# Halved wide sums and two-row statistics in a two-layer graph network with layer norms

## The diff under test

Each wide sum of a pair (128x8x128) is issued as two sums of 128x4x128, and the statistics of a half follow its sum. One `bn_stats` takes two rows: its input is viewed with the two rows as the inner dimension, so that elements alternate between row t and row t + 1, and the instruction's separate results for even and odd elements are the results of the two rows. The combination of even and odd halves falls away, in the first stage and in the second layer, and the chain has fewer links.

```diff
+        def row_stats(dest, at, z, t):
+            return nc.vector.bn_stats(dest[:, at + t:at + t + 2, :].rearrange("p t c -> p (t c)"), z[:, t:t + 2, :].rearrange("p t d -> p d t"))
...
-            def first_sum(k):
-                v.wait_ge(sN_x[k % NX], 32 * (k // NX + 1))
-                nc.vector.tensor_tensor(nx[k % NX], nx[k % NX], plain_h[:, :].unsqueeze(1).to_broadcast([P, PT, D]),
-                                        ALU.add).then_inc(sN["z1"], 1)
+            def first_sum(k, w):
+                if w == 0:
+                    v.wait_ge(sN_x[k % NX], 32 * (k // NX + 1))
+                half = nx[k % NX][:, w * GT:(w + 1) * GT, :]
+                nc.vector.tensor_tensor(half, half, plain_h[:, :].unsqueeze(1).to_broadcast([P, GT, D]), ALU.add).then_inc(sN["z1"], 1)
 
             def first_stat(k, at, t):
-                if t == 0:
-                    v.wait_ge(sN["z1"], k + 1)
-                ins = nc.vector.bn_stats(st_b[:, FIRST + at * PT + t, :], nx[k % NX][:, t, :])
-                if t == PT - 1:
+                if t % GT == 0:
+                    v.wait_ge(sN["z1"], 2 * k + t // GT + 1)
+                ins = row_stats(st_b, FIRST + at * PT, nx[k % NX], t)
+                if t == PT - 2:
                     ins.then_inc(s_stat, 1)
                     stats_done[0] += 1
...
-            def second_sum(k):
-                v.wait_ge(sN["h"], 2 * (k + 1))
-                nc.vector.tensor_tensor(nh[k % NH], nx[k % NX], nh[k % NH], ALU.add).then_inc(sN["z2"], 1)
+            def second_sum(k, w):
+                v.wait_ge(sN["h"], 2 * k + w + 1)
+                half = nh[k % NH][:, w * GT:(w + 1) * GT, :]
+                nc.vector.tensor_tensor(half, nx[k % NX][:, w * GT:(w + 1) * GT, :], half, ALU.add).then_inc(sN["z2"], 1)
 
             def second_stat(k, at, t):
-                if t == 0:
-                    v.wait_ge(sN["z2"], k + 1)
-                ins = nc.vector.bn_stats(st_b[:, SECOND + at * PT + t, :], nh[k % NH][:, t, :])
-                if t == PT - 1:
+                if t % GT == 0:
+                    v.wait_ge(sN["z2"], 2 * k + t // GT + 1)
+                ins = row_stats(st_b, SECOND + at * PT, nh[k % NH], t)
+                if t == PT - 2:
                     ins.then_inc(s_stat, 1)
                     stats_done[0] += 1
...
                 if t == 0:
                     v.wait_ge(sB["z"], g + 1)
-                ins = nc.vector.bn_stats(st_b[:, t, :], bxd[:, g % NXD, t, :])
-                if t == GT - 1:
+                ins = row_stats(st_b, 0, bxd[:, g % NXD, :, :], t)
+                if t == GT - 2:
...
-                rstd, st, tmp = rstd_b[q][:, lo:hi], st_b[:, lo:hi, :], tmp_b
+                rstd, st, tmp = rstd_b[q][:, lo:hi], st_b[:, lo:hi, :], tmp_b[:, lo:hi]
                 v.wait_ge(s_stat, stats_done[0])
-                nc.vector.tensor_tensor(tmp[:, 0, lo:hi], st[:, :, 1], st[:, :, 4], ALU.add)
-                nc.vector.tensor_tensor(tmp[:, 1, lo:hi], st[:, :, 1], st[:, :, 4], ALU.subtract)
-                chain.link(nc.vector.tensor_tensor(tmp[:, 2, lo:hi], st[:, :, 2], st[:, :, 5], ALU.add), beside, 0)
-                nc.vector.tensor_scalar(mean_b[:, lo:hi], tmp[:, 0, lo:hi], 0.5, None, ALU.mult)
-                chain.link(nc.vector.scalar_tensor_tensor(tmp[:, 3, lo:hi], tmp[:, 1, lo:hi], D / 4.0, tmp[:, 1, lo:hi], ALU.mult, ALU.mult), beside, 1)
-                chain.link(nc.vector.tensor_tensor(tmp[:, 3, lo:hi], tmp[:, 3, lo:hi], tmp[:, 2, lo:hi], ALU.add), beside, 2)
-                chain.link(nc.vector.tensor_scalar(var_b[:, lo:hi], tmp[:, 3, lo:hi], 1.0 / D, EPS, ALU.mult, ALU.add), beside, 3)
+                chain.link(nc.vector.tensor_scalar(var_b[:, lo:hi], st[:, :, 2], 1.0 / D, EPS, ALU.mult, ALU.add), beside, 0)
+                nc.vector.tensor_scalar(mean_b[:, lo:hi], st[:, :, 1], -1.0, None, ALU.mult)
...
-                inv_sqrt(chain, rstd, var_b[:, lo:hi], mhalf_b[:, lo:hi], tmp[:, 0, lo:hi], beside, 4)
+                inv_sqrt(chain, rstd, var_b[:, lo:hi], mhalf_b[:, lo:hi], tmp, beside, 1)
...
                     chain.link(nc.vector.tensor_tensor(rstd_b[q][:, 0:GT], rstd_b[q][:, 0:GT], settled[:, g * GT:(g + 1) * GT],
-                                                       ALU.mult), beside, 14)
+                                                       ALU.mult), beside, 11)
                 else:
-                    beside(14)
-                nc.vector.scalar_tensor_tensor(shift_b[q][:, lo:hi], mean_b[:, lo:hi], -1.0, rstd, ALU.mult, ALU.mult).then_inc(s_norm, 1)
+                    beside(11)
+                nc.vector.tensor_tensor(shift_b[q][:, lo:hi], mean_b[:, lo:hi], rstd, ALU.mult).then_inc(s_norm, 1)
...
-                    if i == 6 and now:
-                        first_sum(now[0])
-                    if 7 <= i < 7 + PT:
-                        if now:
-                            first_stat(now[0], 0, i - 7)
-                        elif i < 7 + GT and 0 <= g - 2 < G:
-                            statistic_b(g - 2, i - 7)
+                    if i in (6, 9) and now:
+                        first_sum(now[0], (i - 6) // 3)
+                    if i in (7, 8, 10, 11) and now:
+                        first_stat(now[0], 0, 2 * (i - 7) if i < 9 else 2 * (i - 8))
+                    if i in ((7, 8) if not now else (11,)) and 0 <= g - 2 < G:
+                        for t in (2 * (i - 7),) if not now else range(0, GT, 2):
+                            statistic_b(g - 2, t)
...
-                if 0 <= g - 2 < G and now:
-                    for t in range(GT):
-                        statistic_b(g - 2, t)
                 for k in now[1:]:
-                    first_sum(k)
-                    for t in range(PT):
-                        first_stat(k, 1, t)
+                    for w in range(2):
+                        first_sum(k, w)
+                        for t in range(w * GT, (w + 1) * GT, 2):
+                            first_stat(k, 1, t)
                 if 0 <= g < G:
                     edge_weights(g)
                     select_b(g)
                 for a, k in enumerate(late):
-                    second_sum(k)
-                    for t in range(PT):
-                        second_stat(k, a, t)
+                    for w in range(2):
+                        second_sum(k, w)
+                        for t in range(w * GT, (w + 1) * GT, 2):
+                            second_stat(k, a, t)
...
-                for t in range(n):
-                    ins = nc.vector.bn_stats(nm.st[:, at + t, :], z[:, t, :])
+                for t in range(0, n, 2):
+                    ins = row_stats(nm.st, at, z, t)
...
-            def sums(nm, lo, hi, beside=lambda i: None):
-
-
-                tmp, st = nm.tmp, nm.st
-                nc.vector.tensor_tensor(tmp[:, 0, lo:hi], st[:, lo:hi, 1], st[:, lo:hi, 4], ALU.add)
-                nc.vector.tensor_tensor(tmp[:, 1, lo:hi], st[:, lo:hi, 1], st[:, lo:hi, 4], ALU.subtract)
-                chain.link(nc.vector.tensor_tensor(tmp[:, 2, lo:hi], st[:, lo:hi, 2], st[:, lo:hi, 5], ALU.add), beside, 0)
-                nc.vector.tensor_scalar(nm.mean[:, lo:hi], tmp[:, 0, lo:hi], 0.5, None, ALU.mult)
-                chain.link(nc.vector.scalar_tensor_tensor(tmp[:, 3, lo:hi], tmp[:, 1, lo:hi], D / 4.0, tmp[:, 1, lo:hi], ALU.mult, ALU.mult), beside, 1)
-                chain.link(nc.vector.tensor_tensor(tmp[:, 3, lo:hi], tmp[:, 3, lo:hi], tmp[:, 2, lo:hi], ALU.add), beside, 2)
-                chain.link(nc.vector.tensor_scalar(nm.var[:, lo:hi], tmp[:, 3, lo:hi], 1.0 / D, EPS, ALU.mult, ALU.add), beside, 3)
-                inv_sqrt(chain, nm.rstd[:, lo:hi], nm.var[:, lo:hi], nm.mhalf[:, lo:hi], tmp[:, 0, lo:hi], beside, 4)
+            def sums(nm, lo, hi):
+                chain.link(nc.vector.tensor_scalar(nm.var[:, lo:hi], nm.st[:, lo:hi, 2], 1.0 / D, EPS, ALU.mult, ALU.add))
+                inv_sqrt(chain, nm.rstd[:, lo:hi], nm.var[:, lo:hi], nm.mhalf[:, lo:hi], nm.tmp[:, lo:hi])
...
-                nc.vector.scalar_tensor_tensor(shift_d[b % 2][:, :], norm_d.mean[:, :], -1.0, norm_d.rstd[:, :],
+                nc.vector.scalar_tensor_tensor(shift_d[b % 2][:, :], norm_d.st[:, :, 1], -1.0, norm_d.rstd[:, :],
                                                ALU.mult, ALU.mult).then_inc(sD["norm"], 1)
```

More of the change, by code:

```diff
@@ L171, in gnn_kernel @@
         FIRST, SECOND = GT, GT + 2 * PT
-        st_b = sb("st_b", [P, NC, 6])
-        tmp_b = sb("tmp_b", [P, 4, NC])
+        st_b = sb("st_b", [P, NC, 3])
+        tmp_b = sb("tmp_b", [P, NC])
         mean_b, var_b, mhalf_b = (sb(n, [P, NC]) for n in ("mean_b", "var_b", "mhalf_b"))
@@ L216, in __init__ @@
             def __init__(self, name, n):
-                self.st = sb(name + "_st", [P, n, 6])
-                self.tmp = sb(name + "_tmp", [P, 4, n])
-                self.mean, self.var, self.mhalf = (sb(name + t, [P, n]) for t in ("_mean", "_var", "_mhalf"))
+                self.st = sb(name + "_st", [P, n, 3])
```

(23 more changed lines are left out.)

## The computation

```python
def _layernorm(x, axis=-1, eps=1e-05):
    m = jnp.mean(x, axis=axis, keepdims=True)
    v = jnp.var(x, axis=axis, keepdims=True)
    return (x - m) / jnp.sqrt(v + eps)
...
x = _layernorm(x + _L0_gnn_ref(x, deg_isqrt[:, None], W, b, src, dst), axis=-1)
x = _layernorm(x + _L1_gnn_ref(x, edge_index, edge_attr_64, ...), axis=-1)
```

## Where the time went without the edit

| what | value |
|---|---|
| time, median of 3 | 1418.37 us |
| the profiled execution's own time | 1416.62 us |
| its span | 1414.9 us |
| busy over the span: PE, DVE, ACT, POOL | 69%, 79%, 51%, 73% |
| mean granted TensorE clock | 0.814 of full speed |
| `bn_stats` on first sums (L409), x392 | 109.2 us busy, 284 ns each |
| first sums (L403), x49 | 59.6 us busy, 1217 ns each |
| gathers of target rows (L1204), x200 | 219.6 us busy, 1098 ns each, 61.0 us idle before them, 60.6 of it issue |
| single gathers between 563.3 and 566.7 us | 0.94 to 0.95 us each |

### One profiled run, no edit

One profiled execution on the slowest core, in us unless ns is written; L12 is line 12 of the kernel. 1 busy time (PEld: TensorE's weight loads), 2 busy tenths in 40 slices (PEclk: granted clock), 3 DMA queues, 4 the chain that ended last, 5 costly groups with the idle time before them and its releaser, 6 DMA issues. The chain is left out here.

```text
span 1414.9 us, 22141 instructions
## 1 busy us (share of the span) xinstructions
PE 970.5 (69%) x5915; PEld 779.6 (55%) x5915; DVE 1124.3 (79%) x4820; ACT 715.6 (51%) x1633; POOL 1035.0 (73%) x1011
## 2 busy tenths in 40 slices
PE   4474421457655656666656435999999999999991
PEld 1121421456645645655545334787878878787870
DVE  9999723789999999999999662777777787778772
ACT  0000542768978988969969521234343434343341
POOL 6777777777777777777777746367777777777745
PEclk8566665667878777778868656999999999999995
DMA  5533367777778778787887726455554545454520
GB/s 139 147 103 102 100 183 235 216 242 231 235 243 252 229 240 253 235 258 232 248 255 205 198 52 181 129 155 167 155 168 153 174 149 178 149 175 152 166 73 30
DMA packets 224170, 254.34 MB, mean 180 GB/s; under 512 B 33314, under 2 KB 138623, under 8 KB 224046
## 3 DMA queue, kind: packets, MB, share of 16 engines
q1 hardware_dynamic: 192046, 203.24, 46.2%
q0 software_dynamic: 32000, 49.69, 12.8%
HBM read 164.59 MB, written 91.23 MB: 181 GB/s over the span
## 5 line engine op out<-in xcount | busy, mean ns | idle before, releaser
L1204 POOL DMA_INDIRECT room<-in_x_dram,idx_dst x200 | 219.6, 1098 | 61.0 <-issue 60.6
L1204 POOL DMA_INDIRECT room<-x_tab,idx_x x200 | 192.2, 961 | 97.7 <-issue 59.1
L1204 POOL DMA_INDIRECT tabs<-node_tab,idx_src x200 | 218.0, 1090 | 61.0 <-issue 58.8
L1251 POOL DMA_INDIRECT out_dram<-room,idx_out x200 | 198.9, 995 | 86.3 <-issue 60.2
L703 ACT ACTIVATE room<-room,shift_b,rstd_b 128x128 f32<-128x128 f32 x392 | 155.9, 482 | 200.1 <-DVE shift_b L541 200.0
L1204 POOL DMA_INDIRECT room<-in_x_dram,idx_src x200 | 203.7, 1019 | 68.4 <-issue 60.7
L815 PE MATMUL bank<-ident,room 128*128 128x128 f32 x800 | 146.0, 338 | 120.0 <-ACT room L703 91.1
L908 PE MATMUL bank<-room 128*128 128x128 f32 x400 | 85.4, 381 | 180.4 <-issue 174.3
L815 PEld LDWEIGHTS bank<-ident,room 128*128 128x128 f32 x800 | 122.2, 178 | 129.7 <-ACT room L703 92.7
L908 PEld LDWEIGHTS bank<-room 128*128 128x128 f32 x400 | 73.6, 275 | 189.6 <-issue 184.6
L725 ACT ACTIVATE room<-room,shift_b,rstd_b 128x128 f32<-128x128 f32 x392 | 155.6, 485 | 0.0
(11 more groups left out here) (216 smaller groups left out, 2565.1 us busy)
## 6 DMA issues: line engine op xcount, KB each, us to landing
x_tab<-room SPq DMA_DIRECT2D x147, 256.0 KB, 5.6
room<-key_rows SPq DMA_DIRECT2D x100, 256.0 KB, 5.8
room<-first_rows SPq DMA_DIRECT2D x100, 256.0 KB, 6.0
room<-in_x_dram SPq DMA_DIRECT2D x97, 256.0 KB, 4.4
out_dram<-room SPq DMA_DIRECT2D x97, 256.0 KB, 2.9
src_feat<-room SPq DMA_DIRECT2D x50, 256.0 KB, 2.4
room<-src_feat SPq DMA_DIRECT2D x50, 256.0 KB, 6.4
room<-x_tab SPq DMA_DIRECT2D x50, 256.0 KB, 2.8
```

Of the source, the lines that this page charges most:

```text
L1204: nc.gpsimd.indirect_dma_start(dest, None, table, bass.IndirectOffsetOnAxis(ap=idx[:, at:at + 1], axis=0)).then_inc(s_done, 16)
L1251: nc.gpsimd.indirect_dma_start(out[:, :], bass.IndirectOffsetOnAxis(ap=idx_out[:, at:at + 1], axis=0), dout[:, g % NOUT, t, :], None, boun ...
```

## Expected

VectorE and GpSimd were taken to set the pace together from 300 to 800 us. A full step's +1.6 + 0.4 - 0.65 = +1.3, averaged +1.1, less the slack gave 45 us over 45 to 49 steps: 1463 us, range 1392 to 1487.

## On the chip

Change in run time: -2.9%.

The kernel became faster: 1377.38 us (median of 4, 1374.76 to 1380.66) against 1418.42 us, a ratio of 0.9711 with a 95% interval of 0.9689 to 0.9733. The profiled execution's span is 1373.0 us against 1414.9.

The account below looks back on a forecast made before the run.

Parts of the forecast that it names:

- The step that failed: Two-row statistics on VectorE: far reads at the slow rate, about 0.6 us a pair, +1.6 us a full step.
- the slow rate: 2.2 ns an element, from VectorE's small sums over st_b reading 24 bytes apart; contiguous ones take 1.04.
- The Trainium skill's sentence: Two-row statistics' reads: crossing to a new 16-byte line pays a penalty, so the change is slower; no separate size.
- VectorE's other terms: VectorE's step besides the statistics: five small norm instructions dropped save 0.65 us, the halves give back 0.4.
- Dropping the small instructions of the norm: VectorE's norm: five small instructions fewer save about 0.65 us a step.
- The halves: VectorE's wide sums cut in two: four more fixed costs and waits give back 0.4 us a step.
- GpSimd's gain: Gathers beside halved sums: 0.25 to 0.3 us saved per wide sum, about 0.5 a step, worth nothing if VectorE slows.
- The way to faster: Step loop: interleaved rows stream at 1.04 ns, VectorE and GpSimd both shed 0.5 us a step, near 1394 us; faster 0.28.

## Looking back

### Why the prediction was wrong

It forecast 1463 us (1392 to 1487), slower; 1377.38 was measured, faster.

- **The step that failed** is the price of the two-row statistics. Their elements lie 512 bytes apart, and the prediction gave them the rate of the old small sums, which read 24 bytes apart at 2.2 ns an element: "I expect the far reads at the slow rate: about 0.6 us a pair", 1.6 us more per step. The two-row statistics take 424 ns, and two in a row 0.76 us, so 0.38 us a pair; with the elements read in order the same instruction took 419. The slow rate came from small sums with two inputs that both step 24 bytes. That slope is real: put back into the changed kernel, such a sum took 158 ns with 4 elements and 208 with 28, 2.1 ns an element. But it did not carry over to `bn_stats`, which has one input. Nor does every stepped read cost as much: in the same run a one-input instruction that reads the statistics 12 bytes apart took 164 ns with 4 elements and 180 with 28, 0.7 ns an element. What makes the two-input sums slow was not tried.
- **The Trainium skill's sentence** in "SBUF — State Buffer", the box on SBUF cachelines, that an access crossing to a new 16-byte line pays a penalty, was taken to agree. For `bn_stats` on this chip it does not: 424 against 419 ns, and the measurement decides.
- **VectorE's other terms** were near. Dropping the small instructions of the norm was put at 0.65 us a step; putting them back cost 0.77 us in the median step of VectorE's loop, 0.56 in the mean. The halves were put at +0.4; halving alone took the median step from 11.55 to 11.84 us, +0.29. The statistics gave 0.23 us where +1.6 was forecast, near the 0.3 that ten pairs at 0.38 instead of 0.41 us come to. The three, 0.29 - 0.77 - 0.23, make up the measured 11.55 to 10.84 by the way they were taken, each as the difference between two kernels of one series.
- **That GpSimd's gain is "worth nothing"** hung on the failed step. Once VectorE's step had shrunk, it was paid out: with whole sums beside the shorter step the kernel took 1410.46 us, with halved ones 1377.38. The 400 gathers of the loop lost, beyond the 0.943 us that each takes undisturbed, 60.4 us before and 25.5 after, 0.70 us for each of 50 steps where 0.5 had been estimated.
- **The way to faster** named the right mechanism, both engines shedding time at once, and put it at 0.5 us a step and 1394 us. Both terms were too small: 0.71 and 0.70 us a step. For VectorE the 0.5 did not follow from the prediction's own prices: ten pairs at 0.34 instead of 0.41 us, 0.65 for the norm and 0.4 for the halves come to about 0.95 for a full step, less what the chain hides.

**The main cause:** two engines limited the loop at nearly the same pace, VectorE by its step and GpSimd by gathers that a wide sum holds up, and the change relieved both. With the two-row statistics and the short norm but whole sums the kernel took 1410.46 us: the gathers still lost 56.6 us and VectorE waited 49.3 us for them. With the halved sums alone it took 1414.43 us: the gathers lost 43.2 us, but VectorE's step of 11.84 us ended the loop 20.7 us after the last table gather started. Together they gave 1377.38. With the old norm instructions put back into the changed kernel it took 1406.69 us, VectorE being last again. With both halves issued without statistics between them, all instructions the same, it took 1402.73 us and the gathers lost 55.6 us: the smaller size alone leaves the lost time as it was. Over all kernels the gathers lost 55.6 to 60.4 us where the sums were whole or adjacent and 18.8 to 43.2 where the halves had other work between them.

Of the 41.9 us between the two profiled spans, 38.2 us are shorter gathers up to the end of the loop; 1.9 are the wait for stores before the next stage's first gather (17.0 to 15.1 us), and 1.7 that stage itself (563.0 to 561.3).

What stays open is where the gathers fall. The halves of the second sum cost them only 0.9 us (27.0 as whole sums) and those of the first 23.4 (29.1). Of 39 pairs of first-sum halves 29 held a gather in both: a held gather ends 0.82 us after its half, the next starts 0.30 us later, and by then the second half, which runs from 0.90 to 1.59 us after the first one's end, is under way. Why the first half meets a gather in those 29 pairs and that of the second sum in only 2 of 41 is not shown. With the elements read in order, 33.8 us were lost instead of 25.5, from instructions of the same number and size.

### What to carry to other kernels

When two engines run a stage at the same pace, a part of a change that cures one of them looks worthless when tried alone (0.1% and 0.4% here), and both parts together gave 2.9%; judge such parts in pairs, and ask of each run which engine is last. Where GpSimd issues gathers and is last, cut long two-input sums of VectorE and put other work into the cut; adjacent pieces held one gather like a single sum. Take the cost of an access pattern from the instruction that will use it: 2.1 ns an element for a two-input sum said nothing about `bn_stats`.

### What the runs showed of the hardware

- A gather of 0.943 us that starts while a wide VectorE sum of two SBUF operands runs ends about 0.82 us after the sum's end (0.81 to 0.92 in the kernel before), unless it starts in the sum's last 0.1 us; two adjacent sums held one gather for both (2.24 us). What no such sum explains is 1.1 us in all before the change and 0.4 after, though statistics, which have one input, ran beside many gathers. This fits the Trainium skill, "SBUF — State Buffer", where the section on the memory's two sides says that VectorE and GpSimd share one port pair, held for a whole instruction and, with two SBUF inputs, against a GpSimd operation that reads SBUF. That the port is what holds the gathers, no run here shows by itself.
- `bn_stats` over two interleaved rows gives both rows' statistics in 424 ns, against 2 x 284 ns for two single ones, each from start to end. In a row, though, two single ones took 0.41 us (1.64 us for eight) and the double one 0.38, so instructions that overlap hide most of what is saved.
